# Sorting a sequence's rows by their weight, instead of masking eight products, in the last stage of a four-stage kernel

**Profiler page.** The page is one execution under the profiler, slowest core; times in us unless marked ns, Lnnn a source line. Parts: engine busy times, 40 slices in busy tenths (PEclk is TensorE's granted clock), DMA queues, the critical chain, the costliest instruction groups (busy, mean ns, idle before and its releaser), DMA issues. The chain is left out here.

```text
span 1962.3 us, 67430 instructions
## 1 busy us (share of the span) xinstructions
PE 1681.1 (86%) x28412; PEld 1262.7 (64%) x28413; DVE 1493.3 (76%) x3797; ACT 924.8 (47%) x1906; POOL 812.0 (41%) x779
## 2 busy tenths in 40 slices
PE   5777455299918999999999999999999999995898
PEld 4333354299916776766776776676766676773898
DVE  2888554388767888888888888888888888885774
ACT  2777455266604444444444444444444444442221
POOL 0577667589841223223223223223223223222897
PEclk7887655599958999999999999999999999997899
DMA  7400101122220000000000000000000000000011
GB/s 202 98 1 1 22 23 33 53 63 65 63 92 2 3 3 3 3 3 3 3 3 3 3 3 3 3 3 3 3 3 3 3 3 3 3 3 1 16 32 38
DMA packets 60720, 42.81 MB, mean 22 GB/s; under 512 B 19720, under 2 KB 54800, under 8 KB 59952
## 3 DMA queue, kind: packets, MB, share of 16 engines
q1 hardware_dynamic: 47504, 25.35, 4.9%
q0 software_dynamic: 4352, 8.99, 1.4%
q10 hardware_dynamic: 8608, 4.67, 0.9%
HBM read 24.22 MB, written 14.77 MB: 20 GB/s over the span
## 5 line engine op out<-in xcount | busy, mean ns | idle before, releaser
L1510 POOL TENSOR_TENSOR at_xres<-at_xn,attn_rows 128x512 f32<-128x512 f32 x32 | 40.9, 1278 | 432.4 <-DVE at_xn L382 432.4
L1612 PE MATMUL psum<-attn_w,at_qa 128*128 128x128 f32 x1536 | 196.6, 281 | 0.0
L1658 PE MATMUL psum<-at_vT,attn_w 128*128 128x512 f32 x384 | 180.3, 613 | 9.2 <-ACT at_vT L1464 9.2
L1612 PEld LDWEIGHTS psum<-attn_w,at_qa 128*128 128x128 f32 x1536 | 178.7, 191 | 5.8 <-issue 0.5
L1348 DVE TENSOR_SCALAR at_kb<-at_kf,const 128x512 f32<-128x512 f32 x192 | 158.5, 885 | 0.0
L1515 POOL TENSOR_TENSOR at_xn<-at_sqk,attn_rows 128x512 f32<-128x512 f32 x48 | 61.0, 1271 | 222.8 <-DVE at_sqk L382 222.8
L1354 DVE STREAM_TRANSPOSE at_vb<-at_vT 32x512 uint32<-32x512 uint32 x192 | 134.7, 702 | 1.9
L1890 PE MATMUL psum<-tilesT,ti_masked 128*128 128x128 f32 x1024 | 120.2, 279 | 13.0 <-POOL ti_masked L1852 13.0
L1436 ACT ACTIVATE at_qa<-at_qf,const 128x512 f32<-128x512 f32 x192 | 127.5, 712 | 1.6
L1890 PEld LDWEIGHTS psum<-tilesT,ti_masked 128*128 128x128 f32 x1024 | 118.1, 195 | 14.6 <-issue 14.6
L1370 DVE TENSOR_TENSOR at_weights<-psum,const 128x1024 f32<-128x1024 f32 x96 | 115.6, 1204 | 13.7 <-PE psum L1581 13.5
(11 more groups left out here) (304 smaller groups left out, 4185.5 us busy)
## 6 DMA issues: line engine op xcount, KB each, us to landing
ex_xs<-sorted_x SPq DMA_DIRECT2D x80, 65.0 KB
x<-in_L_attn_x ACTq DMA_DIRECT2D x8, 512.0 KB, 7.6
ex_feats<-token_y SPq DMA_DIRECT2D x4, 1024.0 KB, 7.9
out<-x SPq DMA_DIRECT2D x16, 256.0 KB, 2.3
expert_w<-in_L_ffn_w SPq DMA_DIRECT2D x1, 2048.0 KB, 9.1
attn_w<-in_L_attn_W SPq DMA_DIRECT2D x2, 768.0 KB
token_y<-ex_y,ex_place POOLq DMA_INDIRECT x72
sorted_x<-ex_spare SPq DMA_DIRECT2D x1, 1040.0 KB, 8.3
```

Source lines behind the costliest of these rows:

```text
L1612: last = mm(bank(f.s, 1)[:, c * D:(c + 1) * D], hidden[f.s][:, t, c * P:(c + 1) * P], k.w2[:, f.l, t, :], start=(t == 0 and c == 0), stop= ...
L1658: mm(bank(f.s, c), k.w1[:, f.l, c * P:(c + 1) * P], hT[f.s][:], start=True, stop=True).then_inc(hid_ready, 1)
```

**Timings so far.**

- the profiled execution's time: 1964.28 us
- its span: 1962.3 us
- granted TensorE clock, mean of the span: 0.908
- PE busy: 1681.1 us (86%)
- DVE busy: 1493.3 us (76%)
- ACT busy: 924.8 us (47%)
- POOL busy: 812.0 us (41%)
- masked products, L1890 (PE): 120.2 us, 1024 matmuls
- HBM read, written: 24.22 MB, 14.77 MB

**Computes.**

```
h = layernorm(x) * (1 + cb[b]) + sb[b]                  # per batch b
pe = sinusoid code of the position                      # 1024 x 32
idx[s] = argmax_t  pe[s] . sign(tile_sigs[t])           # one of 8 weights, by the position alone
out[b, s] = W[idx[s]] @ h[b, s] + bias[idx[s]]
x = x + gb[b] * out
```

**Patch.** The rows of each batch are kept in 44 blocks of 32 rows, all rows of a block having the same weight: each weight's rows take whole blocks, so that 1408 rows (11 chunks of 128) hold the 1024 of a batch and the filling. Where a position's row goes (`tile_pos`) and which weight a block has (`block_tile`, `block_at`) is worked out on TensorE and VectorE at the start of the mixer. During attention GpSimd scatters each finished half batch to DRAM (`tile_rows`) in that order, by four indirect transfers. The last stage loads the 11 chunks of every batch, normalises, transposes and modulates them as before, and then does one product per block of 32 rows with a copy of the block's weight, into its own 32 partitions of PSUM; the bias comes by a product with a one-hot matrix. VectorE multiplies by the gate, the rows are stored to DRAM (`tile_y`, four batches side by side), gathered back by position (16 indirect transfers, 128 rows x 2 KB each), added to x and stored. The buffers `tile_rows` are filled with rows of the input by transfers beside the mixer.

```diff
+TB = 32
+TBLOCKS = (SEQ + PT * (TB - 1)) // TB
+TROWS = -(-TBLOCKS * TB // P)
+TBLOCKS = TROWS * (P // TB)
+PAIRED = NB // 2
 ...
 load_weights:
+    for b in range(NB):
+        late.append((k.tile_rows[b][0:SEQ, :], ins["L0_attn_x"][b]))
+        late.append((k.tile_rows[b][SEQ:TROWS * P, :], ins["L0_attn_x"][b, 0:TROWS * P - SEQ, :]))
 ...
 mixer, tensor:
+                picked = k.choice[:].rearrange("p c t -> p (c t)")
+                nc.tensor.matmul(bank(1, R)[:, 0:CPB * PT], cst(k, "before"), picked, start=True, stop=True)
+                nc.tensor.matmul(bank(1, R)[:, CPB * PT:2 * CPB * PT], cst(k, "ones"), picked, start=True, stop=True).then_inc(order_counts, 1)
                 for g in first:
                     transposed(g)
+                pe.wait_ge(order_taken, 1)
                 projections(first)
 ...
 attention, gpsimd, after the last layer of a half batch:
                             nc.gpsimd.tensor_tensor(x4, x4, y, ALU.add).then_inc(outcome_free, 1)
+                            pool.wait_ge(outcome_free, f.turn + 1)
+                            for c in range(GC):
+                                at = k.tile_pos[:, f.half * GC + c:f.half * GC + c + 1]
+                                nc.gpsimd.indirect_dma_start(k.tile_rows[f.batch], bass.IndirectOffsetOnAxis(ap=at, axis=0),
+                                                             k.x[:, f.chunk + c, :], None).then_inc(k.rows_by_pool[f.batch % PAIRED], 16)
 ...
 tiles:
+        PARTS = (slice(0, 4), slice(4, 7), slice(7, TROWS))
+        UNITS = len(PARTS)
+        order = [s * PAIRED + g for g in range(PAIRED) for s in two]
 ...
 sync:
+                for g in range(PAIRED):
+                    sp.wait_ge(scattered[g], POOL + 2 * 16 * CPB)
                     for s in two:
+                        n = 2 * g + s
+                        sp.dma_start(rows[n][:], k.tile_rows[order[n]].rearrange("(r p) d -> p r d", p=P)).then_inc(loaded[g], 16)
+                for n in range(NB):
+                    i, slot = divmod(n, FOUR)
+                    for u, part in enumerate(PARTS):
+                        sp.wait_ge(y_scaled, n * UNITS + u + 1)
+                        to = tile_y[i].rearrange("(r p) w -> p r w", p=P)[:, part, slot * D:(slot + 1) * D]
+                        sp.dma_start(to, rows[n][:, part, :]).then_inc(y_stored[i], 16)
 ...
 vector:
+                def scaled(n, u):
+                    part = PARTS[u]
+                    dve.wait_ge(y_ready, n * UNITS + u + 1)
+                    nc.vector.tensor_tensor(rows[n][:, part, :], Y_bank(n * UNITS + u)[:, 0:size(part) * D].rearrange("p (r d) -> p r d", d=D),
+                                            row_of(k.gb1[:, order[n], :], size(part)), ALU.mult).then_inc(y_scaled, 1)
+                def weights_copied(half):
+                    dve.load(regs, k.block_at[0:1, half * len(regs):(half + 1) * len(regs)])
+                    for j, r in enumerate(regs):
+                        at = dve.snap(r, min_val=0, max_val=(PT - 1) * D)
+                        last = nc.vector.tensor_copy(weights[:, half * len(regs) + j, :], k.tilesT[:].rearrange("d t o -> d (t o)")[:, bass.ds(at, D)])
+                    last.then_inc(weights_ready, 1)
 ...
 scalar:
+                for n in range(NB):
+                    if n + 1 < NB:
+                        deviation(n + 1)
+                    for u in range(UNITS):
+                        modulated(n, u)
+                        if n + 1 < NB:
+                            normalised(n + 1, u)
 ...
 gpsimd:
+                def gather(i, c):
+                    pool.wait_ge(y_stored[i], QUEUE + 16 * FOUR * UNITS)
+                    nc.gpsimd.indirect_dma_start(back[i][:, c, :, :].rearrange("p f d -> p (f d)"), None,
+                                                 tile_y[i], bass.IndirectOffsetOnAxis(ap=k.tile_pos[:, c:c + 1], axis=0)).then_inc(gathered[c // 2], 16)
 ...
 tensor:
-                    for c in range(GC):
-                        for t in range(PT):
-                            last = nc.tensor.matmul(bank(s, B)[:, c * D:(c + 1) * D], masked[s][:, t, c * P:(c + 1) * P], k.tilesT[:, t, :],
-                                                    start=(t == 0), stop=(t == PT - 1))
+                    for j, r in enumerate(range(part.start, part.stop)):
+                        mm(Y_bank(i)[:, j * D:(j + 1) * D], onehot[:, r * P:(r + 1) * P], k.tile_b[:], start=(j == 0), stop=False, skip_group_check=True)
+                    pe.wait_ge(weights_ready, 1 if u == 0 else 2)
+                    pe.wait_ge(hT_ready, i + 1)
+                    for j, r in enumerate(range(part.start, part.stop)):
+                        for q in range(P // TB):
+                            last = mm(Y_bank(i)[q * TB:(q + 1) * TB, j * D:(j + 1) * D], hT[i % 4][:, j * P + q * TB:j * P + (q + 1) * TB],
+                                      weights[:, r * (P // TB) + q, :], start=False, stop=True, skip_group_check=True)
                     last.then_inc(y_ready, 1)
```

More of the change, by code:

```diff
@@ L92, in constants @@
     put("rank8", E - np.arange(E)[None, :])
+    put("channel", p)
     put("minus_half", -0.5)
@@ L449, in mixer @@
         wo = [m.sb(f"mx_wo{s}", [P, D]) for s in two]
+        rank, where = (m.sb(f"mx_{n}", [P, CPB, PT]) for n in ("rank", "where"))
+        runs, resets = (m.sb(f"mx_{n}", [P, PT, CPB + 1]) for n in ("runs", "run_resets"))
+        counted, blocks, ends, starts = (m.sb(f"mx_{n}", [P, PT]) for n in ("counted", "blocks", "ends", "starts"))
+        reached = m.sb("mx_reached", [P, PT, SEQ // TB])
+        past = m.sb("mx_past", [P, TBLOCKS, PT])
+        where_row, block_w = m.sb("mx_where_row", [P, CPB]), m.sb("mx_block_w", [P, TBLOCKS])
         late_count = [0]
@@ L536, in _ @@
                     input_statistics(g)
+                position_order()
                 for g in first:
@@ L783, in experts @@
         scattered = [s_(f"scattered{i}") for i in two]
-        xs_loaded = [s_(f"xs_loaded{q}") for q in range(TQ)]
-        y_stored = [s_(f"y_stored{q}") for q in range(TQ)]
+        xs_loaded, y_stored = k.rows_by_queue, k.rows_by_pool
         rows_free, y_room = s_("rows_free"), s_("y_room")
@@ L1702, in tiles @@
         two = range(2)
[L1703 to L1710, removed]
@@ L1716, in tiles @@
[L1716 to L1736, removed]
+        FOUR = NB // 2
@@ new lines, in tiles @@
+        PARTS = (slice(0, 4), slice(4, 7), slice(7, TROWS))
+        UNITS = len(PARTS)
+        order = [s * PAIRED + g for g in range(PAIRED) for s in two]
+        rows = [m.sb(f"ti_rows{n}", [P, TROWS, D]) for n in range(NB)]
+        hT = [m.sb(f"ti_hT{i}", [P, G]) for i in range(4)]
+        back = [m.sb(f"ti_back{i}", [P, CPB, FOUR, D]) for i in two]
+        onehot = m.sb("ti_onehot", [PT, TROWS * P])
+        weights = m.sb("ti_weights", [P, TBLOCKS, D])
+        minus = m.sb("ti_minus", [P, TROWS])
@@ new lines, in tiles @@
+        act_steps, pool_steps = s_("scalar_steps"), s_("pool_steps")
+        QUEUE, POOL = 16 * (TILES // TQ + 1), 16 * (TILES // TQ)
+        loaded, y_stored = k.rows_by_queue[0:PAIRED], k.rows_by_queue[PAIRED:PAIRED + 2]
+        scattered, gathered = k.rows_by_pool[0:PAIRED], k.rows_by_pool[PAIRED:2 * PAIRED]
+        T_bank = lambda u: k.ps[u % 4]
+        Y_bank = lambda u: k.ps[4 + u % 4]
+        x_four = lambda i, c: k.x[:].rearrange("p (s g c) d -> p g s c d", s=2, c=CPB)[:, 2 * i:2 * i + 2, :, c, :]
@@ new lines, in _ @@
+                for n in range(NB):
[4 more added lines that the diff above has]
+                        sp.dma_start(to, rows[n][:, part, :]).then_inc(y_stored[i], 16)
+                for c in range(CPB):
+                    sp.wait_ge(x_done_vector, c + 1)
+                    for g in two:
+                        sp.dma_start(out_four(1, c)[:, g, :, :], x_four(1, c)[:, g, :, :]).then_inc(k.stored, 16)
@@ L1748, in _ @@
+                sp.wait_ge(k.stored, 16 * 4 * CPB)
             @block.vector
             def _(dve):
[L1750 to L1778, removed]
+                def input_statistics(n):
+                    dve.wait_ge(loaded[n // 2], QUEUE + 2 * 16)
+                    if n > 1:
+                        dve.wait_ge(shift_ready, n - 1)
+                    statistics(nc, lambda r: rows[n][:, r, :], stats[n % 2], mv[n % 2], TROWS).then_inc(stats_ready, 1)
@@ new lines, in scaled @@
+                def scaled(n, u):
[3 more added lines that the diff above has]
+                                            row_of(k.gb1[:, order[n], :], size(part)), ALU.mult).then_inc(y_scaled, 1)
+                regs = [dve.alloc_register(f"ti_block{j}") for j in range(TBLOCKS // 2)]
+                def weights_copied(half):
[4 more added lines that the diff above has]
+                    last.then_inc(weights_ready, 1)
@@ L1787, in _ @@
[L1787 to L1802, removed]
+                for n in range(NB):
+                    if n:
```

(164 more changed lines are left out.)

82 lines of the change are left out of this document (56 added, 26 removed).

**Outcome.** The kernel now needs 1.7% less time.

The changed kernel takes 1931.45 us (median of 4 runs, 1929.1 to 1933.82), the kernel before 1965.21 us beside it; the ratio is 0.9829, 95% interval 0.9812 to 0.9846. It is 34 us faster, clear of noise.

A forecast was written before the change was run, and what follows sets the result against it. The prediction took the masked products on PE to bound the last stage, POOL close behind. It summed 1798.5 + 20 + 64 + 24 to 1906 us of span, 1908 us of time, range 1885 to 1938 us.

The forecast's parts named there:

- end of attention: Start of the rewritten last stage, taken as unchanged at 1798.5 us.
- from there to ScalarE's first rows: From the end of attention until the first batch reaches ScalarE near 1818 us; 20 us.
- eight batches to the last product: Last stage's normalising, modulating and block products: 8 us a batch, waits included, 64 us in all.
- stores, gathers, additions, output: After the products, near 1882 us: last store, eight gathers, 4.2 MB at 287 GB/s, additions and landings; about 24 us.
- strongest way to the other side: Last stage: 32-column products do not overlap, TensorE granted 0.56; 15.6 us a batch, 125 us in all, about 1969 us.
- Attention: set to zero: Scatters in attention lie beside TensorE's or other waits, should cost at most 2 us, left at zero.
- The lead: Ahead of the products: four scatters of about 1 us each, first pair's 1.44 MB at about 287 GB/s, then statistics.
- TensorE's work per batch: Last stage: 66 matmuls and transposes of at most 0.114 us at full clock, 7.5 us, less if 32-column products overlap.

The follow-up runs named there:

- the narrow gathers: The changed kernel with its first eight gathers issued at the same moments but each row 512 B instead of 2 KB; 1937.45 us, ratio 0.9845.

**Why the prediction was right on the whole, and where it missed.**

The main cause of the outcome is as forecast. Before, eight masked products and their masks bound the last stage at 16.4 us a batch; now a batch takes 6.94 us at the full clock. That this was the bound is shown by the kernel before with one masked product and mask instead of eight: 1881.8 us, 82 us less. The measured gain is 34 us because the order that replaces the masks gives about 50 us of it back: 6.9 in attention, 6.7 before the first product, 18.7 while the products run and 16.3 behind them. The forecast was 1908 us with a range of 1885 to 1938 us; 1931.45 us lies inside it, 23 us above the centre. By terms, in the span:

| term of the sum | forecast | measured |
|---|---|---|
| end of attention | 1798.5 us | 1806.1 us |
| from there to ScalarE's first rows | 20 us | 21.3 us (1827.4) |
| eight batches to the last product | 64 us | 79.7 us (1907.1) |
| stores, gathers, additions, output | 24 us | 22.0 us (1929.1) |

**The batches: the term that missed most, by 16 us.** The sum counted 8 us a batch, waits included. That was generous at the full clock (6.94 us) and wrong for the end. Five back-to-back gathers of the first four batches, issued by GpSimd from 1866.9 us on, went with a stumble of TensorE of about 5 us (1.6 us of it standing); the granted clock fell from 1.00 to 0.50, and a batch took 12.6 us from there on. Leaving the eight gathers of these batches out ended the products at 1888 us instead of 1907.1 (and attention 1.1 us earlier), and holding each back until another unit of products was done, with nothing left out, gave 1918.2 us, 13.2 us less than the change. The same stumble and fall of the clock stand in the kernel without the scatters. The prediction looked at gathers only as a charge on the tail and on the DMA engines, not as something that TensorE feels while it works. Its strongest way to the other side, the half clock, thus came true for the last three of the eight batches or so, but at 12.6 us instead of 15.6, since the 32-column products do overlap.

**Attention: set to zero, measured 7.4 us.** The scatters were counted as hidden beside TensorE's work. With them taken out, attention ended at 1798.7 us, as before the change, so the other additions ahead of the last stage (the order of the positions in the mixer, the filling of the buffers) are free at the end, as forecast; the scatters are not. With them, TensorE stood once for 2.2 us after a burst of four, in a stretch that took 28.9 us instead of 24.9, and an operation of VectorE that runs 192 times took 964 ns on average instead of 884. How the 7.4 us divide between these two was not measured.

**The lead: right in size, by other pieces.** After the last addition stand four scatters (5.1 us to the end of the last), then 5.5 us at the end of the block that the sum did not have (0.3 us without the scatters), 6.9 us for the first batch to arrive, and 3.8 us of statistics and deviation. While the loads ran, the DMA engines moved 251 GB/s (1816.6 to 1827.4 us), against 287 assumed.

**TensorE's work per batch: right by two errors.** The count was 66 matmuls at 114 ns. The 114 ns are 7.31 us over 64 records of the kernel before, and these were 32 products, as an f32 product leaves two records and a transpose one. There are 10 chunks, not 11, so a batch has 110 records: 10 transposes, 20 for the bias, 80 for the block products. At 114 ns these would be 12.5 us. The overlap of the block products, a record every 35 ns, brings it back to 6.94. ScalarE is close behind, busy 28.76 of 31.00 us in that stretch, where the sum had 7 us a batch for it. The Trainium skill, page "TensorEngine Tiling (Array Packing)", section "Overview", gives up to four times the speed for products that use 32 columns; the 114 and 35 ns here are a factor of 3.3, which agrees with that as an upper limit.

**What stays open.** Why TensorE stumbles when GpSimd issues five indirect transfers in a row. It is not their volume: with a quarter of the bytes the stumble and the fall of the clock came again. A burst alone does not always do it: of the bursts of four scatters in attention one was followed by such a stand, and three gathers in a row from 1878.6 us on by none. When the gathers were spread they also came 8.4 us later, so the moment as a part of the cause is not excluded. TensorE waited for nothing that the profile shows. The Trainium skill, page "Runtime: NRT & Kernel Launch", section "Instruction fetch mechanics", says that a sequencer fetches its instructions in 16 KiB blocks by a DMA queue of its own; this trace has such a queue (212 packets, 3.47 MB, so 16.4 KB each). A late block would look like this stumble. But one of the queue's packets was moved at 1863.2 us and the next at 1875.8 us, none during the stumble, and TensorE had been back at work since 1874.1 us; 299 matmuls and weight loads started between the two packets, and 299 between the two at the same place of the kernel with spread gathers, 8.7 us apart. So the trace gives no sign that a late block caused the stumble.

**What to carry to other kernels.**

When masks are replaced by an order, first measure the stage with the extra products simply left out: here 82 us were to be had, and the order took 50 of them, 13 of which came back by spreading the gathers. Try indirect transfers one or two at a time between units of TensorE's work rather than five in a burst (13.2 us here), and look at the granted clock for what comes after. Scatters at the end of a block are paid twice: their issue (5.1 us for four) and the standing at the block's end (5.5 us), and the next block's load waits for both; the load itself then took as long as without them (10.7 us from its issue to ScalarE's first rows in either kernel).

**What the runs showed of the hardware that was not expected.**

- A short stumble of TensorE cost more afterwards than in itself: about 5 us of stumble, then the 1.2 GHz level for the remaining 33 us, in which PE was busy 32.90 of 33.00 us. In two other kernels the full clock came back after 13.3 and 13.6 us of such work behind the stumble.
- The same continuous work was granted either level for a long while. In one kernel PE was busy 38.40 of 38.40 us at 0.50 and only then got 1.00; in the changed kernel the same products had 1.00 from 1837.8 us on. Kernels without the scatters, or with the narrow gathers, spread over 17 and 20 us between runs, the changed kernel over 5. The Trainium skill, page "TensorE: Matmul & The Clock Gate", section "What's actually happening", tells that the throttled state is the default and activity releases it; the 38.40 us do not agree with that as a rule without exceptions.
- After a block whose GpSimd ended in indirect scatters, all engines stood 5.5 us, and in the last 4.4 us of it the DMA engines moved nothing; without the scatters it was 0.3 us.
- A 128x512 f32 tensor_scalar of VectorE took 475 ns at the median when no elementwise operation of GpSimd ran beside it, and 1139 to 1489 ns when one did.
- Of the 15 bursts of four scatters issued before TensorE's last work in attention, one was followed by a 2.2 us stand of TensorE, at the same place in three kernels.
